# Weighted edge sweeps of a graph network: a block's VectorE work in another order

## The diff under test

In both weighted sweeps the last four steps of a block on VectorE change places. The product `to_s`, the last reader of the weights in PSUM, now comes right after the window's addition and waits for the third count of `vec` in place of the fourth. The sum `sums` and the vector messages follow it, then the addition of the halves of `v_v` (the fold), and the reduction of `to_s` is last and gives `msg_ready`.

```diff
                             add_window(n, banks[s % 2], bases[s])
-                            dve.wait_ge(vec, n * VEC + 4)
-                            dve.tensor_tensor(
-                                prod[s][:, :, MUL:MUL + V_V].rearrange("p t (o i) -> p t o i", i=MUL // 2),
-                                v_v[:, :, :, 0:MUL // 2], v_v[:, :, :, MUL // 2:], ALU.add)
+                            dve.wait_ge(vec, n * VEC + 3)
                             dve.tensor_tensor(to_s[:, :, :, :], w_s,
                                               scaled[:, :, None, 0:2 * MUL].broadcast_to([P, TILES, MUL, 2 * MUL]),
                                               ALU.mult).then_inc(w_used, 1)
                             dve.tensor_reduce(sums[:, :, :], s_v[:, :, :, :], AX, ALU.add).then_inc(vec, 1)
-                            dve.wait_ge(w_used, n + 3)
-                            dve.tensor_reduce(prod[s][:, :, 0:MUL], to_s[:, :, :, :], AX, ALU.add)
                             dve.wait_ge(vec, n * VEC + 5)
                             dve.tensor_tensor(prod[s][:, :, MUL + V_V:].rearrange("p t (o m) -> p t o m", m=3),
                                               sums[:, :, :, None].broadcast_to([P, TILES, MUL, 3]), harm,
-                                              ALU.mult).then_inc(msg_ready, 1)
+                                              sums[:, :, :, None].broadcast_to([P, TILES, MUL, 3]), harm, ALU.mult)
+                            dve.tensor_tensor(
+                                prod[s][:, :, MUL:MUL + V_V].rearrange("p t (o i) -> p t o i", i=MUL // 2),
+                                v_v[:, :, :, 0:MUL // 2], v_v[:, :, :, MUL // 2:], ALU.add)
+                            dve.wait_ge(w_used, n + 3)
+                            dve.tensor_reduce(prod[s][:, :, 0:MUL], to_s[:, :, :, :], AX, ALU.add)\
+                               .then_inc(msg_ready, 1)
```

More of the change, by code:

```diff
@@ L808, in _ @@
                             dve.tensor_reduce(sums[:, :, :], s_v[:, :, :, :], AX, ALU.add).then_inc(vec, 1)
-                            dve.wait_ge(w_used, n + 3)
-                            dve.tensor_reduce(prod[s][:, :, 0:MUL], to_s[:, :, :, :], AX, ALU.add)
                             dve.wait_ge(vec, n * VEC + 5)
                             dve.tensor_tensor(prod[s][:, :, MUL + V_V:].rearrange("p t (o m) -> p t o m", m=3),
-                                              sums[:, :, :, None].broadcast_to([P, TILES, MUL, 3]), harm,
-                                              ALU.mult).then_inc(msg_ready, 1)
+                                              sums[:, :, :, None].broadcast_to([P, TILES, MUL, 3]), harm, ALU.mult)
[5 more added lines that the diff above has]
+                               .then_inc(msg_ready, 1)
                     win.next_window(p)
```

## The program it belongs to

```python
x = silu(edge_radial @ W1 + b1); x = silu(x @ W2 + b2); tpw = x @ W3 + b3
W00, W110, W01, W10 = the four 8x8 matrices of tpw of each edge
hs_e, hv_e = h[src, :8], h[src, 8:].reshape(-1, 8, 3)
sh0, sh1 = edge_sh[:, 0], edge_sh[:, 1:4]
m0 = ALPHA * (einsum('eu,euw->ew', hs_e * sh0, W00)
              + INV_SQRT3 * einsum('eui,ei,euw->ew', hv_e, sh1, W110))
m1 = ALPHA * (einsum('eu,ei,euw->ewi', hs_e, sh1, W01)
              + einsum('eui,euw->ewi', hv_e * sh0, W10))
agg = segment_sum(concatenate([m0, m1]), dst)
```

## Where the time went without the edit

| | before |
|---|---|
| median of three runs | 14575.92 us |
| profiled execution, its own time | 14662.11 us |
| its span in the profile | 14659.9 us |
| TensorE busy | 12422.4 us (85%) |
| VectorE busy | 12169.1 us (83%) |
| GpSimd busy | 9120.7 us (62%) |
| ScalarE busy | 5829.3 us (40%) |
| mean granted TensorE clock | 0.691 |

### One profiled run, no edit

The page is one execution under the profiler, slowest core; times in us unless marked ns, Lnnn a source line. Parts: engine busy times, 40 slices in busy tenths (PEclk is TensorE's granted clock), DMA queues, the critical chain, the costliest instruction groups (busy, mean ns, idle before and its releaser), DMA issues. The chain is left out here.

```text
span 14659.9 us, 303219 instructions
## 1 busy us (share of the span) xinstructions
PE 12422.4 (85%) x89467; PEld 9314.8 (64%) x89467; DVE 12169.1 (83%) x24377; ACT 5829.3 (40%) x12984; POOL 9120.7 (62%) x9516
## 2 busy tenths in 40 slices
PE   7999899888877877777777799799788888888888
PEld 4666666655567777777777677677555555555555
DVE  7999999999977777777777579579698988888897
ACT  2222222222234444444444576476433333333333
POOL 6777777777757777777777100100277777777775
PEclk6666666666655555555555599789787777777777
DMA  1111111111111111111111365365211111111111
GB/s 42 28 28 28 28 28 28 28 28 28 28 20 20 20 20 20 20 20 20 20 20 20 121 230 195 127 226 199 73 18 18 18 18 18 18 18 18 18 18 18
DMA packets 1127468, 699.79 MB, mean 48 GB/s; under 512 B 853602, under 2 KB 1063245, under 8 KB 1126862
## 3 DMA queue, kind: packets, MB, share of 16 engines
q1 hardware_dynamic: 823208, 542.05, 12.9%
q0 software_dynamic: 304160, 156.34, 6.8%
HBM read 681.29 MB, written 16.07 MB: 48 GB/s over the span
## 5 line engine op out<-in xcount | busy, mean ns | idle before, releaser
L587 POOL DMA_INDIRECT weighted_rows<-x_after_convolved,weighted_idx x3140 | 3029.1, 965 | 1118.8 <-issue 920.6
L587 POOL DMA_INDIRECT weighted_rows<-in_x,weighted_idx x3140 | 3033.7, 966 | 1032.2 <-issue 913.8
L933 POOL DMA_INDIRECT coupled_rows<-x_after_weighted,coupled_idx x3125 | 2949.1, 944 | 961.7 <-issue 950.1
L704 ACT ACTIVATE weighted_weights_ps<-weighted_seeds 128x1344 f32<-128x1344 f32 x1263 | 1632.4, 1293 | 3569.8 <-DVE weighted_to_s L805 3506.7
L944 PE MATMUL coupled_win<-coupled_onehot,coupled_prod 128*125 128x64 f32 x12500 | 2484.8, 390 | 665.0 <-DVE coupled_prod L1137 664.7
L615 PE MATMUL weighted_weights_ps<-weighted_w_out,weighted_hidden 64*128 64x256 f32 x10096 | 2355.7, 550 | 809.8 <-ACT weighted_weights_ps L704 799.5
L944 PEld LDWEIGHTS coupled_win<-coupled_onehot,coupled_prod 128*125 128x125 f32 x12500 | 2430.1, 305 | 703.9 <-DVE coupled_prod L1137 703.6
L626 PEld LDWEIGHTS weighted_weights_ps<-weighted_onehot,weighted_prod 128*128 128x128 f32 x12560 | 2071.3, 253 | 753.4 <-issue 745.8
L615 PEld LDWEIGHTS weighted_weights_ps<-weighted_w_out,weighted_hidden 64*128 64x128 f32 x10096 | 1504.2, 262 | 1278.6 <-issue 1181.5
L626 PE MATMUL weighted_weights_ps<-weighted_onehot,weighted_prod 128*128 128x64 f32 x12560 | 2270.4, 346 | 0.0
L794 DVE TENSOR_TENSOR weighted_v_v<-weighted_weights_ps,weighted_scaled 128x320 f32<-128x320 f32 x3768 | 1954.8, 574 | 0.0
(11 more groups left out here) (230 smaller groups left out, 15533.1 us busy)
## 6 DMA issues: line engine op xcount, KB each, us to landing
cells_src<-cell_sources SPq DMA_DIRECT2D x496, 800.0 KB
weighted_feat<-in_ef SPq DMA_DIRECT2D x635, 80.0 KB
weighted_rows<-in_x,weighted_idx POOLq DMA_INDIRECT x3140
weighted_rows<-x_after_convolved,weighted_idx POOLq DMA_INDIRECT x3140, 2.3
coupled_rows<-x_after_weighted,coupled_idx POOLq DMA_INDIRECT x3125, 2.3
weighted_idx<-in_src_blocks SPq DMA_DIRECT2D x1264, 2.5 KB
weighted_sh<-in_sh SPq DMA_DIRECT2D x1264, 10.0 KB
coupled_sh<-in_sh SPq DMA_DIRECT2D x630, 22.5 KB
```

Source lines behind the costliest of these rows:

```text
L587: pool.indirect_dma_start(rows[s][:, t, :], None, table, bass.IndirectOffsetOnAxis(ap=idx[s][:, t:t + 1].bitcast(U32), axis=0))\
L704: nc.scalar.activation(banks[bank][:, 0:WIN_AT + WINDOW], seeds[:, :], ACT.Copy).then_inc(seeded, 1)
L933: pool.indirect_dma_start(rows[s][:, t, :], None, table, bass.IndirectOffsetOnAxis(ap=idx[s][:, t:t + 1].bitcast(U32), axis=0))\
```

## Timing with the edit

The kernel now needs 1.5% more time.

| | before | changed |
|---|---|---|
| median | 14590.27 us (4 runs, 14555.26 to 14630.72) | 14808.67 us (4 runs, 14791.34 to 14831.80) |
| ratio to before | 1 | 1.0149, 95% interval 1.0119 to 1.0180 |
| span of the profiled execution | 14659.9 us | 14789.1 us |
| first weighted sweep, us a block | 6.36 | 6.25 |
| last weighted sweep, us a block | 6.42 | 6.79 |

The changed kernel is slower by 218 us (14808.67 - 14590.27). The last three rows are worked out from the traces: a sweep is measured from its first product `s_v` to its last, 627 block intervals, and the clock is averaged over the same time. Times 627, the last sweep lost 232 us and the first gained 68 us. Everything between them took 33 us less.

A forecast was written before the change was run, and what follows sets the result against it. The prediction took GpSimd's gathers to bound both weighted sweeps and expected half of GpSimd's own waits to go: 14576 - 55 = about 14525 us, between 14450 and 14600, with VectorE's added 0.1 us a block hidden.

The forecast's parts named there:

- Both weighted sweeps run at GpSimd's pace: First and last weighted sweeps: GpSimd's gathers and issue pauses set the pace, 6.29 us a block in each.
- small waits that could only shrink: GpSimd's waits for TensorE's scatter, 36.0 and 75.9 us in the two sweeps; these 112 us are about all that can be won.
- halved: GpSimd's own waits in the weighted sweeps: an estimated half of them goes, some 55 us.
- The earlier release: Each weighted-sweep block: w_used comes 0.58 us sooner, so ScalarE's seed and TensorE's next weights can follow as much sooner.
- The stall of about 0.1 us a block, hidden: VectorE's harmonics product must wait for the sum's end, about 0.1 us more a block, hidden by 0.65 us idle time.
- The way to the other side: If VectorE sets the pace in most blocks, 0.1 us counts 1256 times, 126 us; slower by over 0.5% had chance 0.07.
- The gathers were taken as fixed at 6.29 us a block: GpSimd in both weighted sweeps: 3140 gathers each, busy time and issue pauses making 6.29 us a block.

## Afterwards

### Why the prediction was wrong

The forecast was 14525 us with a range of 14450 to 14600; measured were 14808.67 us, 218 us above the kernel before's 14590.27. The main cause is TensorE's clock in the last weighted sweep: its mean fell from 0.79 to 0.69 of full speed, because the stretches at 1.2 GHz became longer (24.4 us in the mean and not 10.5), and the sweep went from 6.42 to 6.79 us a block, which is 232 us over 627 blocks. With six matmuls that nobody reads put into TensorE's wait for the seed (ScalarE's refill of the PSUM bank with the biases), the changed kernel's clock in that sweep rose to 0.95, the sweep to 6.27 us a block, and the kernel took 14524.73 us.

- **"Both weighted sweeps run at GpSimd's pace", so that a faster hand-over can only win. This step failed for the last sweep.** GpSimd's busy time and pauses make 6.29 us a block, against 6.42 measured, and the 0.13 us between them was read as small waits that could only shrink. The 6.42 us were the mean of two regimes. At 1.2 GHz TensorE set the pace, with 15.77 us for a pair of blocks; at 2.4 GHz the other engines made up for it with 11.45 us a pair. GpSimd's 12.6 us a pair hid both. The changed kernel spent 61% of the sweep at 1.2 GHz and not 42%. GpSimd's wait for TensorE rose from 75.9 to 339.2 us instead of being halved. The mean clock of 0.79 stood in the trace before; split by windows of 3 us it shows a clock that moves between 1.00 and 0.50.
- **The earlier release: right in size, wrong in effect.** It was forecast at 0.58 us, and the median end of the last product moved by 0.57, from 4.01 to 3.44 us after the block's start. TensorE's wait for the seed fell from 246.5 to 134.4 us of 2500. None of it reached the end. TensorE waits for the seed at the full clock; at 1.2 GHz, where it sets the pace, it waited for it once in the whole sweep in either kernel. More of the sweep now ran at 1.2 GHz, so that a weights matmul took 531 ns in the mean and not 496.
- **The stall of about 0.1 us a block, hidden.** Right: the block ends at 5.45 and not at 5.34 us, and with this part of the change alone (harmonics ahead of the last reduction) the kernel took 14603.36 us, ratio 1.0012 (0.9986 to 1.0039).
- **The way to the other side was the wrong one.** It was put at 14700 us, by VectorE's longer block. VectorE's part costs nothing alone. With the other part alone, the product with the last weights ahead of the fold, the kernel took 15097.29 us, at a clock of 0.68 in the last sweep.
- **The gathers were taken as fixed at 6.29 us a block.** They depend on VectorE's order: a gather that starts while VectorE runs a `tensor_tensor` with both inputs in SBUF takes longer, and ends 0.82 us after that operation (in the kernel before, all 198 gathers that started well inside the fold, the addition of the halves of `v_v`, took over 0.97 us, and none of the 937 that had started when the fold began). In the first sweep a gather took 966 ns in the mean before and 944 in the changed kernel, which gave back 68 us there between the two profiled executions. The code of before, left as it was in that sweep, needed 6.30 us a block and not 6.36 in another execution (that with the six matmuls in the last sweep alone), so the gain lies between some 30 and 70 us. With the product ahead of the fold alone a gather took 1010 ns and the first sweep 6.58 us a block.

What stays open is why the fold behind the product keeps the clock low for longer. The moment of the release does not explain it alone: in the new order the kernel took 14808.67, 14761.64 and 14766.65 us with the release 3.44, about 3.84 and 4.15 us after the block's start, while the old order, with it at 4.01, took 14590.27. Shown is that the order lengthens the stretches at 1.2 GHz (mean 10.5 us before, 24.4 after; 20.6 to 25.7 us in all four kernels with the fold behind the product, 8.2 us with the harmonics alone moved) and that the clock carries the loss. How VectorE's last steps and the gathers shift TensorE's idle time against the moments at which the clock is set was not isolated.

### What to carry to other kernels

Where the mean granted clock of a stage lies between its two levels, cut the stage into windows of a few microseconds and read the pace at either level before calling one engine the bound: a mean that looks like the third engine's pace can hide a stage that TensorE bounds for half of its time. An earlier hand-over can then make it slower, and a few matmuls that nobody reads in TensorE's one long wait can be worth more than the hand-over: here 1.9% between 14808.67 and 14524.73 us. Of a reorder with two parts, time each part alone; here one cost 3.4% and the other nothing, and together they cost 1.5%. And where GpSimd's gathers set the pace, see which VectorE operations with both inputs in SBUF are running when they start.

### What the runs showed of the hardware

A gather's time on GpSimd depends on what VectorE does when the gather starts. Of 3130 gathers in the first sweep, 299 took over 1.0 us before, 11 in the changed kernel, 20 with the harmonics ahead of the last reduction alone, and 761 with the product ahead of the fold alone; an undisturbed one took 0.94 us. One of the long ones, in the timeline of the kernel before:

```profile
2009.58 0.65 DVE L802 TENSOR_TENSOR weighted_prod<-weighted_v_v 128x480 f32<-128x480 f32 x1
2009.64 1.41 POOL L587 DMA_INDIRECT weighted_rows<-in_x,weighted_idx  x1 [0.30 <-issue]
2010.15 0.82 DVE L805 TENSOR_TENSOR weighted_to_s<-weighted_weights_ps,weighted_scaled 128x640 f32<-128x640 f32 x1
2010.88 0.47 DVE L808 TENSOR_REDUCE weighted_sums<-weighted_s_v 128x40 f32<-128x320 f32 x1
```

It started 0.06 us into the fold, which adds two halves of `v_v` in SBUF, and ended at 2011.05, 0.82 us after the fold's end at 2010.23. Counted over both weighted sweeps of all eight kernels, 4108 gathers took over 0.97 us, and each of them ended 0.81 to 0.84 us after the end of a VectorE `tensor_tensor` with both inputs in SBUF: the fold, the product with the harmonics, one of the two products of rows and harmonics ahead of it, or the one-hot comparison. Of the shorter gathers at most 7% in any kernel end so. Which of the two starts first decides: in the kernel before, all 198 gathers that started over 0.07 us into a fold with over 0.2 us of it left were long, and none of the 937 in which a fold started. So another order of the same VectorE operations holds up another number of gathers.

The Trainium skill, in "SBUF — State Buffer", section "Who interferes with whom", says that a VectorE instruction with two SBUF inputs contends with a GpSimd instruction that reads SBUF, and that issue order decides who blocks. A gather reads its indices from SBUF. The trace agrees for these gathers, with the 0.82 us after the fold's end; VectorE's product `to_s`, which reads one input from PSUM, ends close to some of them only because it follows the fold.

The other thing is how sharp the clock's dependence is. The hand-over that should keep TensorE better fed left it 61% of a sweep at half its clock, and 406.3 us of useless matmuls in 2500 made the same sweep faster.
